# A decoder layer on eight cores: x also loaded turned, plain f32 projections with centred weights, rope on VectorE, centred wo

## The diff under test

The host also lays x out turned (`x_t`), and it is loaded beside x. Weights of k and v are centred on the chip: TensorE multiplies them by a matrix of 1/512, and VectorE subtracts the result. Products of all tiles are then plain f32 products of the turned x as it comes; only the own tile is centred and turned on the chip. The inverse deviation is applied when v is stored and when k and q are split. VectorE does the two rope products from PSUM, GpSimd their sum. The loads and the steps of every engine have a new order. wo is centred by GpSimd, so that x2 is turned without a subtraction of its mean. Two masks of a bank are added by one product. Looks on ScalarE go from 7 to 10, and on VectorE from 14 to 11.

```diff
-SEQ = [0, 1, 2, 3, 4, OWN, 5, 6, 7]
+SEQ = [0, 1, 2, 3, OWN, 4, 5, 6, 7]
 OWN_AT = SEQ.index(OWN)
-TILE_STEP = [s for s, t in enumerate(SEQ) if t != OWN]
+STEP = {t: s for s, t in enumerate(SEQ)}
+NORMED = [0, OWN, 1, 2, 3, 4, 5, 6, 7]
+SLOT = {t: n for n, t in enumerate(NORMED)}
...
-ACT_LOOKS = 7
-DVE_LOOKS = LOOKS[ACT_LOOKS:ACT_LOOKS + 2] + [("down", a, PIECE) for a in range(0, FC * HID, PIECE)] + LOOKS[ACT_LOOKS + 2:]
+ACT_LOOKS = 10
+DVE_LOOKS = LOOKS[ACT_LOOKS:] + [("down", a, PIECE) for a in range(0, FC * HID, PIECE)]
 LOOKS = LOOKS[:ACT_LOOKS]
 
 
-QT_BANK = [4, 7, 2, 3]
-QE_ACT = [(0, 0), (2, 0), (2, 1), (3, 0), (1, 0), (1, 1)]
-QE_DVE = [(0, 1), (3, 1)]
+PROJ_BANK = [4, 5, 7]
+MEAN_BANK, OWN_T_BANK, OWN_BANK = 0, 2, 3
+QT_BANK = [0, 1, 2, 3]
+QE_ACT = [(0, 0), (0, 1), (1, 1), (2, 0), (2, 1)]
+QE_DVE = [(1, 0), (3, 1), (3, 0)]
...
+    def row(t):
+        dve.extend([("LN", SLOT[t]), ("MEAN", SLOT[t])])
+        pool.append(("LN", SLOT[t]))
+
+    def rotated(t):
+        dve.append(("KM", t))
+        pool.append(("KA", t))
+
+    pe += [("WARM", 13, TURNED[1]), ("WMEAN",), ("PJ", 0), ("PJ", 1), ("PJ", 2), ("XT",), ("KT", 0), ("PJ", 3), ("KT", 1), ("PJ", OWN), ("KT", 2),
+           ("PJ", 4), ("KT", 3), ("PJ", 5), ("QT", 0), ("KT", 4), ("PJ", 6), ("QT", 1), ("KT", 5), ("PJ", 7), ("KT", 6)]
+    act += [("V", 0), ("KH", 0), ("V", 1), ("KH", 1), ("XC",), ("V", 2), ("KE", 0), ("KH", 2), ("V", 3), ("KE", 1), ("KH", 3), ("KE", 2),
+            ("QH", 0), ("QH", 1), ("V", 4), ("KE", 3), ("KH", 4), ("QE", 0, 0), ("QE", 0, 1), ("V", 5), ("KE", 4), ("KH", 5), ("QE", 1, 1),
+            ("V", 6), ("KH", 6), ("KE", 5), ("QE", 2, 0), ("QE", 2, 1), ("V", 7), ("KE", 6), ("KH", 7), ("KE", 7)]
+    dve += [("WC", k) for k in range(HT)]
+    row(0)
+    row(OWN)
+    dve.append(("XN",))
+    rotated(0)
+    row(1)
+    rotated(1)
+    dve.append(("KL", 0))
+    row(2)
+    rotated(2)
+    dve.append(("KL", 1))
+    row(3)
+    rotated(3)
+    dve.append(("KL", 2))
+    row(4)
+    dve.append(("KL", 3))
+    row(5)
+    pool.append(("GU", 0))
+    dve += [("QM", 0), ("QM", 1)]
+    pool += [("QA", 0), ("QA", 1)]
+    rotated(4)
+    dve += [("QL", 0), ("QL", 1), ("KL", 4)]
+    pool.append(("GU", 1))
+    row(6)
+    rotated(5)
+    row(7)
+    dve += [("KL", 5), ("QE", 1, 0)]
+    pool.append(("GU", 2))
+    rotated(6)
+    dve += [("KL", 6), ("QE", 3, 1), ("QE", 3, 0)]
+    rotated(7)
     pool += [("LATE",), ("GU", 3), ("DOWN",)]
 
 
@@ -171,24 +159,33 @@
     for g, part in [(0, 1), (0, 2), (0, 3), (1, 3), (1, 2)]:
         score(g, part)
         pe.append(("KT", TT - 1) if (g, part) == (0, 1) else ("WARM", 2, TURNED[0]))
+        if (g, part) == (0, 1):
+            dve.append(("KL", TT - 1))
     act += looks[:2]
...
-    pool += [("MP", 1), ("WO_SPLIT", 0)]
+    wo_steps = [[("WO_SUM", HID // 2, h, 1) for h in range(GQ)],
+                [("WO_SUM", HID // 4, h, 2) for h in (0, 2)] + [("WO_SUM", HID >> k, 0, GQ) for k in (3, 4, 5)],
+                [("WO_SUM", HID >> k, 0, GQ) for k in (6, 7, 8, 9)] + [("WO_SPLIT", 0)], [("WO_SPLIT", 1)], [("WO_SPLIT", 2), ("WO_SPLIT", 3)]]
+    pool += [("MP", 1)] + wo_steps[0]
     for g in range(NKV):
...
-    act += looks[2:4] + [("OC", 1), ("SILU",), ("AX",)] + looks[4:] + [("XU",)]
-    dve += dve_looks[2:8] + [("B", 0)] + dve_looks[8:11] + [("B", 1)] + dve_looks[11:12] + [("AX",)] + dve_looks[12:]
+    act += looks[5:7] + [("OC", 1), ("SILU",), ("AX",)] + looks[7:] + [("XU",)]
+    dve += dve_looks[4:10] + [("B", 0)] + dve_looks[10:] + [("B", 1), ("AX",)]
     dve += [("Y1_STATS",), ("MOST",), ("TURNED",), ("Y1",), ("FLAG",), ("X2_STATS",), ("X2",), ("XU",)]
-    pe += [("WARM", 5, TURNED[0]), ("MOST",), ("WARM", 5, TURNED[0]), ("LARGE",)]
+    pe += [("WARM", 5, TURNED[0]), ("MOST",), ("WARM", 5, TURNED[0]), ("XU",), ("LARGE",)]
     pool += [("Y1",), ("X2",), ("XU",)]
     return pe, act, dve, pool
...
-        def rotate(ops, step, raw, rot, with_cos, with_sin, table):
+        def turn(raw, with_cos, with_sin, table):
 
             count, half = raw.shape[1] // HD, HD // 2
 
-            def tab(k, lo, hi):
-                return table(k)[:, lo:hi].unsqueeze(1).broadcast_to([P, count, hi - lo])
-
-            r, c, s = (a.rearrange("p (h d) -> p h d", d=HD) for a in (raw, with_cos, with_sin))
-            ops.tensor_tensor(c, r, tab(0, 0, HD), ALU.mult)
-            ops.tensor_tensor(s[:, :, 0:half], r[:, :, half:HD], tab(1, 0, half), ALU.mult)
-            step(ops.tensor_tensor(s[:, :, half:HD], r[:, :, 0:half], tab(1, half, HD), ALU.mult))
-            return ops.tensor_tensor(rot, with_cos, with_sin, ALU.add)
+            def tab(k):
+                return table(k).unsqueeze(1).broadcast_to([P, count, HD])
+
+            def swapped(a):
+                return a.rearrange("p (h two d) -> p h two d", two=2, d=half)[:, :, ::-1]
+
+            nc.vector.tensor_tensor(heads(with_cos), heads(raw), tab(0), ALU.mult)
+            return nc.vector.tensor_tensor(with_sin.rearrange("p (h two d) -> p h two d", two=2, d=half), swapped(raw),
+                                           tab(1).rearrange("p h (two d) -> p h two d", two=2), ALU.mult)
 
         def heads(a):
             return a.rearrange("p (h d) -> p h d", d=HD)
...
+            load(wkv_raw[:], w_kv, wkv_loaded)
+            load(xT[:, 0], x_t[0], xT_loaded[0])
             load(x_tile(0), x[0], x_loaded[0])
-            load(wkv_raw[:], w_kv, wkv_loaded)
+            load(xT[:, 1], x_t[1], xT_loaded[1])
+            load(x_tile(OWN), x_own, x_loaded[OWN])
+            load(rope_k_sb[:], rope_k, rope_k_loaded)
             load(ident_sb[:], ident, ident_loaded)
-            load(x_tile(1), x[1], x_loaded[1])
-            load(rope_k_sb[:], rope_k, rope_k_loaded)
-            for s in range(2, len(SEQ)):
-                if s == 3:
+            for t in range(2, TT):
+                load(xT[:, t], x_t[t], xT_loaded[t])
+                load(x_tile(t - 1), x[t - 1], x_loaded[t - 1])
+                if t == 3:
                     load(wq_raw[:], w_q, wq_loaded)
-                load(x_tile(s), x_own if SEQ[s] == OWN else x[SEQ[s]], x_loaded[s])
-                if s == OWN_AT:
                     load(rope_q_sb[:], rope_q, rope_q_loaded)
+            load(x_tile(TT - 1), x[TT - 1], x_loaded[TT - 1])
             load(mask_sb[:, S - 2 * P:S], mask_s, masks_loaded)
             load(late_raw[:], late_key, masks_loaded)
+
+            sp.wait_ge(stats_ready, len(SEQ))
+            load(wo_raw[:], wo, wo_loaded)
             load(up_sc[:], up_scale, scales_loaded)
             load(gate_sc[:], gate_scale.partition_broadcast(P), scales_loaded)
             load(down_sc[:], down_scale.partition_broadcast(P), scales_loaded)
-
-            sp.wait_ge(xn_ready, len(SEQ))
-            load(wo_raw[:], wo, wo_loaded)
...
+                elif kind == "WO_SUM":
+
+                    width, h, count = item[1:]
+                    if width == HID // 2 and h == 0:
+                        pool.wait_ge(wo_loaded, 16)
+                    src = wo_raw[:, h:h + count] if width == HID // 2 else wo_half[:, h:h + count, 0:2 * width]
+                    nc.gpsimd.tensor_tensor(wo_half[:, h:h + count, 0:width], src[:, :, 0:width], src[:, :, width:2 * width], ALU.add).then_inc(wo_sum_ready, 1)
+                    wo_sums[0] += 1
+                    if h + count == GQ:
+                        pool.wait_ge(wo_sum_ready, wo_sums[0])
                 elif kind == "WO_SPLIT":
                     h = item[1]
                     if h == 0:
-                        pool.wait_ge(wo_loaded, 16)
+                        nc.gpsimd.tensor_scalar(wo_mean[:], wo_half[:, :, 0], -1.0 / HID, 0.0, ALU.mult, ALU.add).then_inc(wo_mean_ready, 1)
+                        pool.wait_ge(wo_mean_ready, 1)
+                    nc.gpsimd.tensor_scalar(wo_raw[:, h], wo_raw[:, h], 1.0, wo_mean[:, h:h + 1], ALU.mult, ALU.add).then_inc(wo_centred, 1)
+                    pool.wait_ge(wo_centred, h + 1)
                     nc.gpsimd.tensor_copy(wo_hi[:, h], wo_raw[:, h]).then_inc(wo_hi_ready, 1)
                     pool.wait_ge(wo_hi_ready, h + 1)
...
+                if kind == "XC":
+                    act.wait_ge(xt_done, 1)
+                    nc.scalar.copy(own_T[:].rearrange("p k q -> p (k q)"), bank[OWN_T_BANK][:]).then_inc(own_T_ready, 1)
+                elif kind == "V":
+
+                    t = item[1]
+                    act.wait_ge(kmul_ready, t + 1)
+                    act.wait_ge(rstd_ready, SLOT[t] + 1)
+                    nc.scalar.activation(v_sb[:, t, :, 0:HD], proj_bank(t)[:, KW:2 * KW].rearrange("p (g d) -> p g d", d=HD), ACT.Copy,
+                                         scale=rstd[:, SLOT[t]:SLOT[t] + 1]).then_inc(v_ready, 1)
...
+                elif kind == "WC":
+
                     k = item[1]
-                    dve.wait_ge(wkv_hi_ready, k + 1)
-                    cols = slice(KW * k, KW * (k + 1))
...
```

(129 more changed lines are left out.)

151 lines of the change are left out of this document (43 added, 108 removed).

## The computation

```python
def _layernorm(x, eps=1e-05):
    return (x - mean(x)) / sqrt(var(x) + eps)

# attention, with h = _layernorm(x)
q = heads(h @ Wq.T); k = heads(h @ Wk.T); v = heads(h @ Wv.T)
q = q * cos + rotate_half(q) * sin          # k likewise
attn = softmax(causal(q @ k.T / sqrt(16)))
x = x + _layernorm((attn @ v) @ Wo.T)
# feed-forward, with h = _layernorm(x)
x = x + _layernorm(((silu(h @ gate.T) * (h @ up.T)) @ down.T))
```

## Baseline

| | us |
|---|---|
| time, median of 3 runs | 124.05 (123.86 to 124.4) |
| time of the profiled execution | 123.96 |
| its span, slowest core | 122.2 |
| PE busy | 103.6 (85%) |
| DVE busy | 91.3 (75%) |
| ACT busy | 67.9 (56%) |
| POOL busy | 44.8 (37%) |

### One profiled run, no edit

How to read it: one execution, slowest core, us unless ns; L and a number is a source line. 1 busy time by engine, 2 the same in 40 slices (tenths; PEclk the granted TensorE clock), 3 DMA queues, 4 the chain that set the end, 5 groups by cost and what they waited for, 6 DMA issues and landing times.

```text
span 122.2 us, 2113 instructions; the slowest of 8 cores (120.5 to 122.2 us)
## 1 busy us (share of the span) xinstructions
PE 103.6 (85%) x706; PEld 75.2 (62%) x706; DVE 91.3 (75%) x193; ACT 67.9 (56%) x133; POOL 44.8 (37%) x91
## 2 busy tenths in 40 slices
PE   6645989799787799999999998996996999999900
PEld 2115988588677547777745676652653688888700
DVE  5438798876896899999996399999986335547462
ACT  4051485964677996898835589696750122405100
POOL 7832389898859312656740100000014300000020
PEclk9985599999999999999999999999999999999997
DMA  2999999999999999999300000000000000000002
GB/s 82 193 320 280 310 304 283 149 276 349 333 338 338 346 338 365 359 347 329 156 0 0 5 0 0 0 0 0 8 0 0 0 0 0 0 0 5 8 0 86
DMA packets 3900, 18.04 MB, mean 148 GB/s; under 512 B 688, under 2 KB 1456, under 8 KB 2992
## 3 DMA queue, kind: packets, MB, share of 16 engines
q0 software_dynamic: 720, 11.01, 27.0%
q1 hardware_dynamic: 3168, 6.87, 20.7%
HBM read 17.62 MB, written 0.26 MB: 146 GB/s over the span
## 4 chain that ended last, share of the span: by engine, by line
PE 50%; DVE 16%; issue 9%; ACT 4%; POOL 1%; DVEq 0%; ACTq 0%
PE bank L962 28%; PE score L962 19%; DVE looked_dve L818 3%; DVE score L800 2%; PE score L978 2%; PE bank L978 2%; DVE xn L757 1%; DVE xT_lo L784 1%; DVE stats L730 1%; ACT k_st L652 1%; ACT qT L660 1%; ACT xT_hi L627 1%; DVE q_cos L424 1%; POOL rstd L522 1%; DVE q_sin L426 1%
## 5 line engine op out<-in xcount | busy, mean ns | idle before, releaser
L800 DVE CUSTOM_DVE_ANT_0 score<-score,mask_sb 128x512 f32<-128x512 f32 (+3 forms) x32 | 25.6, 853 | 3.9 <-PE score L962 3.8
L522 POOL TENSOR_TENSOR rstd<-mv,expo 128x1 f32<-128x1 f32 x12 | 7.7, 642 | 48.5 <-DVE mv L737 48.5
L673 ACT ACTIVATE prob<-bank 128x512 f32<-128x512 f32 (+2 forms) x40 | 20.4, 559 | 8.4 <-PE bank L962 7.4
L962 PE MATMUL bank<-qT,kT 128*128 128x512 f32 (+3 forms) x64 | 16.9, 332 | 1.0 <-ACT prob L673 0.3
L962 PE MATMUL bank<-no_data 128*128 128x512 bf16 x43 | 13.5, 436 | 2.2 <-issue 1.2
L962 PE MATMUL score<-kT,qT 128*128 128x512 f32 (+1 forms) x48 | 15.1, 396 | 0.1
L962 PEld LDWEIGHTS bank<-qT,kT 128*128 128x128 f32 x64 | 10.6, 188 | 5.8 <-ACT prob L673 2.9
L978 PE MATMUL bank<-ident_sb,xn 128*128 128x128 f32 x36 | 6.7, 315 | 6.3 <-DVE xn L757 3.8
L978 PEld LDWEIGHTS bank<-ident_sb,xn 128*128 128x128 f32 x36 | 4.5, 158 | 8.9 <-DVE xn L757 5.8
L962 PE MATMUL bank<-prob,v_sb 128*32 128x448 f32 (+7 forms) x128 | 9.2, 411 | 0.0
L962 PE MATMUL bank<-late_sb 128*128 128x64 bf16 x64 | 8.8, 199 | 0.0
(11 more groups left out here) (144 smaller groups left out, 245.2 us busy)
## 6 DMA issues: line engine op xcount, KB each, us to landing
w_gu_first<-ffn_gu POOLq DMA_DIRECT2D x3, 2048.0 KB, 17.0
w_down<-ffn_down POOLq DMA_DIRECT2D x1, 3584.0 KB, 21.8
x_sb<-x SPq DMA_DIRECT2D x8, 256.0 KB, 10.2
wq_raw<-w_q SPq DMA_DIRECT2D x1, 1024.0 KB, 9.8
wo_raw<-wo SPq DMA_DIRECT2D x1, 1024.0 KB, 14.1
w_gu_last<-ffn_gu POOLq DMA_DIRECT2D x1, 1024.0 KB, 11.9
gate_sc<-gate_scale SPq DMA_DIRECT2D x1, 896.0 KB, 11.3
wkv_raw<-w_kv SPq DMA_DIRECT2D x1, 512.0 KB, 5.6
```

The source lines that it names most:

```text
L522: nc.gpsimd.tensor_tensor(rstd[:, slot:slot + 1], mv[:, slot, 1:2], expo[:], ALU.pow).then_inc(rstd_ready, 1)
L673: nc.scalar.activation(prob[:, g % CG, PROB_AT[b]:PROB_AT[b + 1]], bank[SHIFTED[turn % 3]][:, ST_FIRST[b]:ST_FIRST[b] + ST_WIDTH[b]], ACT. ...
L800: op = nc.vector.tensor_tensor_reduce(sc, sc, mask_sb[:, S - width:S], 1.0, -3 * BIG, ALU.add, ALU.max, rowmax[:, g, qb:qb + 1])
L962: return nc.tensor.matmul(o, l, r, start=start, stop=stop)
```

## Timing with the edit

Faster: a run takes 0.9% less time than it did.

The changed kernel takes 123.08 us (median of 20 runs), against 124.09 us for the kernel before on the same chips: a ratio of 0.991, with a 95% interval of 0.989 to 0.993. That is 1.0 us faster; 117.0 us had been forecast. Two of the 20 runs, at 128.71 and 128.83 us, fell into a slower state in which two cores show a granted clock of 0.84, and every ratio here leaves such runs out. The profiled execution took 122.93 us, and its slowest core spans 121.1 us.

A forecast was written before the change was run, and what follows sets the result against it. From 10 to about 42 us no engine was taken as full; a relay of work between engines set the pace. 124.05 - 5.5 - 1 - 0.7 = 116.9 us; predicted 117.0 us, 8 times in 10 between 113.0 and 121.5 us.

The forecast's parts named there:

- The earlier start: First stage, 10 to about 42 us: first scores come at about 36 us instead of 42, 5.5 us saved.
- The engines' work: First stage: VectorE loses some 8 us net, ScalarE and GpSimd about as much; TensorE keeps its load.
- The plain f32 product: First stage, TensorE: two to four times a 0.23 us product, so four of 256 columns take 1.1 to 1.8 us a tile.
- The merged masks: Heads, 60 to 70 us, where TensorE is full: merged masks save about 1 us.
- The stretch ahead of the feed-forward: Centring of x2 leaves the path and its turning moves ahead of the register load: 0.7 us saved.
- Moving the looks: Looks moved between engines: they give nothing.
- The way to end slower that was named: Loads: 2.1 MB more (7 us) delays x and weights, scores start no earlier, VectorE stalls: 126 us; slower given 0.07.

## Afterwards

### Why the prediction was wrong

The forecast was 117.0 us, from a sum of three terms: 5.5 us from an earlier start of the scores, 1 us from merged masks, 0.7 us in front of the feed-forward. The kernel took 123.08 us against 124.09 us, 1.0 us faster. Times at a point of the work are medians of the eight cores below, unless the slowest core is named.

**Main cause: new work on GpSimd stood in front of the heads' maxima.** Before TensorE can finish a key head's shifted scores, GpSimd has to write that head's row maxima as a high and a low part (a maximum, for short). To centre wo, the change gives GpSimd sums, means and a subtraction, and puts them with the splits of wo, in portions of 2.8, 3.2, 4.2, 2.7 and 8.1 us (slowest core, from the start of the first to the end of the last instruction), into the one list that also makes each head's maximum. Heads follow each other every 3.5 us, and a maximum takes 0.45 us, so about 3.0 us are free for each, and about 7 us ahead of the seventh (7.4 us lay between the last two maxima on GpSimd before). The maxima slipped, TensorE was idle for 2 of the 10 us from 50 us on, and the 1.75 us that the kernel was ahead at the first exponential had become 0.45 us of delay at the last copy of the attention's output, which ends the heads. With the same work only cut into other portions, and the last split moved behind the last maximum, the time fell to 121.86 us (ratio 0.977 instead of 0.991), and the heads ended 1.85 us earlier.

Two things made the maxima late, and no run parts them wholly. The portion of 4.2 us, in front of the fifth maximum, cost TensorE 1.2 to 1.3 us on every core. The load of wo, which the first portion has to wait for, cost it 0.9 to 1.4 us more on four cores, at the third maximum, and at most 0.35 us on the other four. The refitted portions took both away, as only half of the sums then stood behind the landing.

The forecast weighed the change's work on the engines of the first stage, but put the work on wo, on GpSimd in the heads, at nothing, although the diff shows it and GpSimd's old load there, 6.4 of 10 us, left too little room. This is the step that failed.

**The earlier start: right in kind, a little smaller, and wrong as a gain.** First scores were forecast at about 36 us instead of 42. On the slowest core they came at 35.7 us, but instead of 40.4: the 42 us were read 1.6 us too late, so that this is a gain of 4.7 us (4.4 us in the median), not 5.5. The engines' work fell about as forecast: from 10 to 42 us before and from 8 to 36 us after, VectorE is busy for 26.0 and 17.9 us, ScalarE for 21.7 and 14.2 us, GpSimd for 23.5 and 12.3 us. But behind the first scores 2.65 us of the gain went at once. VectorE copied q for the later heads before it applied rope to the last key tile, so TensorE sat idle for 2.4 us right after the first scores, and on the slowest core its granted clock averaged 0.80 from 35 to 40 us and 0.86 from 40 to 45 us. The forecast took an earlier first score as an earlier everything; this is the second step that failed. With the last key tile put first, the first exponential came 1.75 us earlier still, and the time did not move (123.39 us, ratio 0.994), as GpSimd's queue, which waits for wo, took it all. With the portions refitted as well, the time was 120.50 us (ratio 0.969).

That leaves about 3.5 us to the forecast. By the medians of that run's trace, 1.0 us of it is the smaller gain at the first scores, 0.6 us the hand-over that is still longer than before, 1.75 us the heads that are still longer, and 1 us the masks; the stretch behind the heads gave about 0.9 us more than was counted.

**The plain f32 product: a little dearer than estimated.** The four products of a tile were put at 1.1 to 1.8 us, as two to four times products of 0.23 us for 512 columns (which is 0.9 to 1.8 us). They take 1.89 us:

```profile
30.15 1.89 PE L936 MATMUL bank<-wkv,xT 128*128 128x256 f32 x8
```

The trace shows two records for each product, and 1.89 us for four products of 256 columns is 0.47 us each, or 4.4 cycles a column at 2.4 GHz. The Trainium skill, page "FP8 and Floating Point Precision", section "TensorE Precision Notes", states four passes through the array for true FP32; the trace agrees.

**The merged masks: 0.1 to 0.15 us instead of 1 us.** The timeline of TensorE in the kernel before has two products of 64 columns, and the next product behind them:

```profile
47.99 0.23 PE L962 MATMUL bank<-late_sb 128*128 128x64 bf16 x2
48.06 0.60 PE L962 MATMUL score<-kT,qT 128*128 128x512 f32 x2
```

and the changed kernel has one of 128 columns in their place:

```profile
46.45 0.23 PE L936 MATMUL bank<-late_sb 128*128 128x128 bf16 x1
46.49 0.59 PE L936 MATMUL score<-kT,qT 128*128 128x512 f32 x2
```

From start to end both take 0.23 us, but products overlap, and the next one starts 0.07 us behind the two and 0.04 us behind the one. So a merge saves 0.03 us, and from 60 to 70 us, where TensorE was full and the saving was expected, there are four of them: 0.1 us. The heads agree. With all work on wo moved behind the seventh maximum, and the masks merged, they took 35.45 us from the first exponential to the last copy of the attention's output, and 35.6 us before. The term was mis-sized by nearly all of its 1 us.

**The stretch ahead of the feed-forward: right in kind, undersized.** 0.7 us were counted. From the start of the sum that makes x2 to the first product of the feed-forward the slowest core took 3.65 us before and takes 2.31 us now:

```profile
91.74 0.75 DVE L814 SCALAR_TENSOR_TENSOR x<-score,rstd,x 128x512 f32<-128x512 f32 x1
...
92.54 0.66 PE L952 MATMUL score<-ident_sb,x 128*128 128x128 f32 x4
...
93.58 0.81 PE L936 MATMUL bank<-no_data 128*128 128x512 bf16 x3 [0.39 <-issue]
...
94.05 1.27 PE L936 MATMUL bank<-w_gu_first,x2T_hi 128*128 128x512 f32 x4
```

The first product of the feed-forward is the last of these rows. The register load of 1.13 us now runs while x2 is turned and its high part is written, so only 0.39 us of it shows, where the forecast had counted most of it as staying on the path. That is 1.3 us. Another 0.45 us comes from VectorE, which has no look left in front of the second division of the attention's output by the sums of exponentials: from the last copy of that output to the division it was 1.78 us and is 1.33 us on the slowest core. Moving the looks had been forecast to give nothing; with the looks alone put back to their old engines and places, those 1.33 us were 1.82 us, but the time was 122.75 us (ratio 0.989), no different within the intervals, since the heads had got 0.7 us shorter.

**The way to end slower that was named, did not happen.** It was 2.1 MB more of transfers that delay x and the weights. The transfers did last longer (the load of wo took 16.2 us from issue to landing instead of 14.1 us on the slowest cores), but the first scores came when forecast. The load of wo has a smaller share in what went wrong: nobody waited for it before, GpSimd waited 0.6 to 1.9 us for it in the changed kernel, and once the start of the heads was moved forward, 2.2 to 3.3 us.

What stays open: no run issued the load of wo earlier, since its place in memory is that of x and it has to wait for the last statistics. What is left to win there was not measured, and the share of that load in the loss is read from the waits alone.

### What to carry to other kernels

A change that frees one stage and adds "off the path" work to another engine is costed stage by stage and engine by engine. For an engine that runs an ordered list, the question is not its busy share but whether each portion of new work fits the gap before the next thing that somebody waits for; the same work in other portions was worth 1.4% here (ratio 0.991 to 0.977). If a portion starts with a wait for a load, count the time from the landing to the next hand-over, on every core. And an earlier first result is a gain only as far as the next hand-over: follow it to the first, the middle and the last instruction of the stage behind it.

### What was not expected of the hardware

- Small operations of GpSimd beside VectorE's looks, which read w_down twice from SBUF, lasted as long as the look: sums of 128x128, 128x64 and 128x32 took 1326, 1182 and 1117 ns, against 457, 317 and 251 ns where no look ran, and the mean look of w_down itself went from 1219 to 1351 ns. A subtraction of 128x512 took 2.14 us beside looks and 1.27 us without. The Trainium skill, page "SBUF — State Buffer", section "SBUF: two separate sides", calls the port pair that VectorE and GpSimd share "an exclusive lock, not a bandwidth split"; the trace agrees, as work of 0.25 us is not slowed by a share but waits for a whole look.
- The record of a short product says little of what it costs. A product that adds a mask has 0.20 us with 64 columns, and 0.23 us with 128 columns or for two with 64. But the next product starts 0.04 us behind one of 128 columns and 0.07 us behind two of 64, so a merge gives 0.03 us where TensorE is full.
- The fall of TensorE's granted clock after its idle 2.4 us differed by core, though the cores had the same idle time (2.35 to 2.36 us). From 40 to 45 us it was 0.71 to 0.86 of full speed on four cores, in the mean of its two levels (1.2 and 2.4 GHz), and 1.00 on the other four. On the first four the longest product of scores took 0.92 to 0.99 us, on the others 0.57 to 0.59 us; the former had the first exponential at 45.3 to 45.9 us, the latter at 43.6 to 44.7 us. At the last copy of o the two groups overlap, 82.6 to 83.6 and 82.1 to 83.4 us, so most of this too was lost again: the four cores that were ahead are those on which TensorE then waited 0.9 to 1.4 us for the third maximum, behind the landing of wo.
